# A state-space layer with a mixture of experts on 8 cores: the state of the prefix as a weighted sum over tokens, and the sequence cut at 10 chunks

## The chip, the cores and the metric

The kernel runs on the 8 cores of one Trainium2 chip. Each core has five engines with a queue of instructions of its own: PE (TensorE) multiplies matrices into PSUM, DVE (VectorE), ACT (ScalarE) and POOL (GpSimd) work on tiles of 128 partitions, SP issues DMAs. They meet at semaphores alone. The metric is the device time of the slowest core, in microseconds (us). The cores exchange nothing.

## The reference

```
xi, res = split(x @ W_in)                       # x: 4 sequences, 4096 tokens, 1024
xi = silu(causal_conv4(xi) + conv_b)            # 2048 channels
Bm, Cm = split(xi @ W_xproj)                    # 16 states each
delta = softplus(xi @ W_dt + b_dt);  A = -exp(A_log)
# for each token, over 16 states n and 2048 channels:
h = h * exp(delta * A[n]) + delta * Bm[n] * xi
y = sum_n(h * Cm[n])
...
x = layernorm(x + ((y + xi * D_param) * silu(res)) @ W_out)
x = layernorm(x + experts(x))                   # top 2 of 16, and 2 shared
```

The recurrence over h couples all tokens of a sequence. Everything else is done token by token, apart from the convolution's reach of three tokens back.

## The kernel before

Two cores share a sequence. It is cut into 16 chunks of TA = 256 tokens. The even core (role 0, `Plan(SPLIT, 0)`) computes chunks 0 to 10 whole. The odd core (role 1, `Plan(NCH, SPLIT)`) needs the state h at the end of chunk 10, and computes it itself: for chunks 0 to 10, its prefix, it makes all that h depends on (input projection, convolution, silu, B, delta, the scan) and no y; chunks 11 to 15 are its own and computed whole. After this front comes a tail on the core's own tokens: output projection, norm, routing, experts and the second norm, in tiles of 128 tokens (22 on an even core, 10 on an odd one). Both roles are in one program, behind a branch; names end in a or b after the role.

A chunk has 8 pairs of channel tiles (2 x 128 channels), and a pair has 16 states n. One item i is a pair and a state: q = i // 16, n = i % 16, and NU = 128 items make a chunk. R0 = 128 x (prefix chunks) is the first item of an own chunk. The steps g = i + 128 set the order by hand: in each step every engine's loop does its part of item i (`scan` at L854 to L861 on VectorE, `make_decay` at L744 to L750 on ScalarE, one item ahead, `make_dbu` at L391 to L398 on POOL, four ahead), and the table `tasks_at` adds the dense work (xi, cv, bc, dt, rs) of the chunk after it: TensorE in its step, ScalarE's evictions LAG = 3 steps later, the sigmoid of silu behind them in four further instructions, and VectorE's products `mul_sig` (L848) and `make_du` (L841) in steps that the list `pl.mul` fixes. Of these, the xi and cv tasks stand in the first half of a chunk alone.

For a prefix item this is done:
- ScalarE: `make_decay` writes exp(delta * A[n]) for 255 columns of each half to one of two PSUM banks (the first column stays 0). `put_first` (L759) writes the first column of four items' dBu, `keep_two` (L767) copies the last column of two items' h to `carry`.
- POOL: `make_dbu` writes delta * u * B[n], 2 x 255 columns, to one of RB = 8 buffers. Once a pair, `make_first` (L421, L424, L431) makes `first`, the first columns of its 16 states, from the previous chunk's carry. Now and then POOL starts a DMA that converts weights for the tail (L447).
- VectorE: `scan` runs the recurrence over 2 x 256 columns and writes h to `ym`.

Once a pair, ScalarE copies delta to PSUM (`copy_delta`, L734) for `make_du`, and makes the decay over the first token (`first_decay`, L697); `log_delta` (L689) is the logarithm of softplus. In an own chunk VectorE and POOL also multiply h by C[n] (`make_ym`, L872 and L409), TensorE sums the 16 states (L615), VectorE applies the gate (`gate`, L881), and the carry is copied item by item (L774).

## Time and profile before

| | us |
|---|---|
| median of 3 runs | 3868.91 (3866.13 to 3874.27) |
| the profiled run | 3863.82 |
| its span, slowest core (7) | 3862.3 |
| even cores | 3689.1 to 3696.4 |
| odd cores | 3857.0 to 3862.3 |
| core 7, VectorE busy | 3048.6 (79%) |
| core 7, POOL busy | 3014.7 (78%) |
| core 7, ScalarE busy | 2549.6 (66%) |
| core 7, TensorE busy | 2171.6 (56%) |

A core's span runs from its first to its last instruction. A record's length holds the time in which its result is still on the way, so that records of one engine overlap by a little: how long an instruction holds its engine is read from one start to the next. The busy shares of the whole span mix the front and the tail, so the stages are looked at apart.

### The profile page before, as it was taken

The page shows a single profiled execution, that of the slowest core. Times are in us where ns is not written, and L with a number is a line of the kernel's source. Part 1 is how long each engine was busy: PE and PEld are TensorE (multiplying, and loading weights), DVE is VectorE, ACT ScalarE, POOL GpSimd, SP SyncE. Part 2 cuts the span into 40 slices and gives each one's busy share as a digit, 9 for nine tenths or more (in the row PEclk, how much of TensorE's full clock was granted, in tenths as well). Part 3 has the DMA queues.
Part 4 walks back from the last instruction along what each step waited for, and adds up shares of the span by engine and source line. Part 5 has one row for each costly group of instructions (what it writes and reads, how often), then busy time and mean ns, then how long its engine had stood idle before and what let it go on. Part 6 is the DMA issues. An engine that isn't in the chain of part 4 may idle for free.

```text
span 3862.3 us, 64930 instructions; the slowest of 8 cores (3689.1 to 3862.3 us)
## 1 busy us (share of the span) xinstructions
PE 2171.6 (56%) x11415; PEld 1313.2 (34%) x11415; DVE 3048.6 (79%) x3383; ACT 2549.6 (66%) x6071; POOL 3014.7 (78%) x2841
## 2 busy tenths in 40 slices
PE   0024443445344354444434488988888887486792
PEld 0013332323233232323323355545454433133341
DVE  0006699999999999999999999999999999455225
ACT  0027687979888797988879787877778666121122
POOL 1007799999999999999999999999999999202342
PEclk9567776767676676867667698999999899788996
DMA  8994654544446454532423433424243320532855
GB/s 107 120 169 131 132 143 123 145 127 127 137 121 151 118 147 121 145 109 87 126 94 110 124 106 97 133 76 154 82 142 88 89 75 12 174 91 104 316 221 207
DMA packets 149261, 490.56 MB, mean 127 GB/s; under 512 B 25233, under 2 KB 74385, under 8 KB 124075
## 3 DMA queue, kind: packets, MB, share of 16 engines
q1 hardware_dynamic: 133643, 371.77, 30.8%
q0 software_dynamic: 15200, 114.53, 15.6%
q14 instruction: 316, 2.59, 0.3%
q8 instruction: 102, 1.67, 0.2%
HBM read 538.18 MB, written 104.95 MB: 167 GB/s over the span
## 4 chain that ended last, share of the span: by engine, by line
issue 25%; DVE 18%; PE 16%; ACT 14%; POOL 11%; another core or an unknown queue 6%; DMA 6%; DVEq 1%; SPq 1%; ACTq 1%; POOLq 0%
POOL dBub L398 9%; DVE ymb L861 9%; PE PP L615 5%; ACT PP L750 5%; DVE PP L861 3%; PE PP L1475 3%; PE PP L602 2%; PE PP L574 2%; ACT carryb L767 1%; DVE ymb L872 1%; DMA accb<-Ws_f 1%; ACT dBub L759 1%; DMA wdt1b<-Wd_bf 1%; PE PP L1068 1%
## 5 line engine op out<-in xcount | busy, mean ns | idle before, releaser
L861 DVE TENSOR_TENSOR_SCAN ymb<-PP,dBub 128x512 f32<-128x512 f32 x1408 | 1631.1, 1211 | 77.0 <-ACT PP L750 28.4
L615 PE MATMUL PP<-ymb,sid128b 128*128 128x512 f32 x1280 | 646.6, 627 | 165.0 <-DVE ymb L872 49.1
L861 DVE TENSOR_TENSOR_SCAN PP<-PP,dBub 128x512 f32<-128x512 f32 x440 | 533.3, 1220 | 12.8 <-DVE ymb L872 0.9
L615 PEld LDWEIGHTS PP<-ymb,sid128b 128*128 128x128 f32 x1280 | 226.3, 197 | 423.1 <-issue 416.3
L750 ACT ACTIVATE PP<-d0b,negAb 128x510 f32<-128x510 f32 x352 | 241.4, 686 | 99.1 <-DVE ymb L861 51.7
L750 ACT ACTIVATE PP<-d1b,negAb 128x510 f32<-128x510 f32 x352 | 241.3, 685 | 94.8 <-DVE ymb L861 46.8
L750 ACT ACTIVATE PP<-d2b,negAb 128x510 f32<-128x510 f32 x336 | 230.3, 686 | 88.0 <-DVE ymb L861 49.3
L750 ACT ACTIVATE PP<-d4b,negAb 128x510 f32<-128x510 f32 x336 | 230.2, 685 | 88.1 <-DVE ymb L861 45.2
L585 PE MATMUL PP<-xirawb,wcv1b 128*128 128x256 bf16 x512 | 104.5, 373 | 324.6 <-ACT xirawb L651 281.3
L750 ACT ACTIVATE PP<-d3b,negAb 128x510 f32<-128x510 f32 x336 | 230.1, 685 | 82.8 <-DVE ymb L861 43.7
L750 ACT ACTIVATE PP<-d5b,negAb 128x510 f32<-128x510 f32 x336 | 230.2, 685 | 82.0 <-DVE ymb L861 39.7
L421 POOL TENSOR_TENSOR fpartb<-e0b,carryb 128x32 f32<-128x32 f32 x128 | 32.3, 252 | 285.4 <-DMA b00b<-b_hbm 285.4
L585 PE MATMUL PP<-xirawb,wcv0b 128*128 128x256 bf16 x512 | 76.9, 299 | 233.4 <-DMA wcv0b<-cv_bf 122.6
L602 PE MATMUL PP<-xib0b,wdt1b 128*128 128x256 bf16 x1056 | 136.2, 291 | 95.2 <-DMA wdt1b<-Wd_bf 29.2
L585 PEld LDWEIGHTS PP<-xirawb,wcv1b 128*128 128x128 bf16 x512 | 60.4, 126 | 370.5 <-issue 351.4
L602 PE MATMUL PP<-xib1b,wdt0b 128*128 128x256 bf16 x1056 | 142.4, 299 | 62.4 <-ACT d3b L676 19.2
L602 PE MATMUL PP<-xib1b,wdt1b 128*128 128x256 bf16 x992 | 126.4, 289 | 79.0 <-ACT d1b L676 29.5
L1037 POOL DMA_INDIRECT ids_hbm<-tokidb,posib x20 | 19.4, 971 | 189.6 <-DVE posib L1320 185.3
L602 PE MATMUL PP<-xib0b,wdt0b 128*128 128x256 bf16 x992 | 129.9, 294 | 50.9 <-ACT d1b L676 15.5
L602 PEld LDWEIGHTS PP<-xib0b,wdt1b 128*128 128x128 bf16 x1056 | 108.7, 104 | 129.9 <-issue 111.3
L574 PE MATMUL PP<-xb0b,wx0b 128*128 128x256 bf16 x464 | 73.1, 325 | 130.3 <-DMA wx0b<-Wi_bf 80.3
L602 PEld LDWEIGHTS PP<-xib1b,wdt0b 128*128 128x128 bf16 x1056 | 111.5, 107 | 102.6 <-issue 81.2
(474 smaller groups left out, 7236.9 us busy)
## 6 DMA issues: line engine op xcount, KB each, us to landing
wdt0b<-Wd_bf SPq DMA_DIRECT2D x64, 1024.0 KB, 5.8
wdt1b<-Wd_bf SPq DMA_DIRECT2D x64, 1024.0 KB, 6.3
Wr_bf<-Wr_f POOLq DMA_DIRECT2D x32, 1024.0 KB, 9.5
wx0b<-Wi_bf SPq DMA_DIRECT2D x56, 512.0 KB, 4.0
wx1b<-Wi_bf SPq DMA_DIRECT2D x56, 512.0 KB, 4.2
wx2b<-Wi_bf SPq DMA_DIRECT2D x56, 512.0 KB, 4.2
...
```

The lines of the kernel that those rows point to most:

```text
L398: ge.tensor_tensor(rest(dBu[i % RB]), rest(du[q % 2][:]), bcl[n][:, 1:TA].rearrange("p (o t) -> p o t", o=1).broadcast_to([128, 2, TA - 1] ...
L574: mm = te.matmul(b[:, c * TA:(c + 1) * TA], wx[j % NX][:, (c * 8 + q) * 128:(c * 8 + q + 1) * 128], xb[k % 2][:, q * TA:(q + 1) * TA], sta ...
L585: mm = te.matmul(b[:, c * TA:(c + 1) * TA], wcv[j % NCV][:, (c * 4 + tap) * 128:(c * 4 + tap + 1) * 128], xr3[:, 2 * p + c, tap:tap + TA], ...
L602: mm = te.matmul(b[:, c * TA:(c + 1) * TA], wdt[j % NDT][:, (c * CT + q) * 128:(c * CT + q + 1) * 128], xib[k % 2][:, q * TA:(q + 1) * TA] ...
L615: mm = te.matmul(yP, sid128[:], ym[i % RY], start=(n == 0), stop=(n == NST - 1))
L750: se.activation(out=rest(decay[i % 2]), in_=rest(d_b[q % RD][:]), func=AF.Exp, scale=negA[:, n:n + 1]).then_inc(s_dA, 1)
L759: se.activation(out=dBuA[:, 4 * (g % 2) * UW:4 * (g % 2 + 1) * UW].rearrange("p (a c t) -> p a c t", c=2, t=TA)[:, :, :, 0], in_=first[q % ...
L767: se.activation(out=carry[:, c:c + 4].rearrange("p (a c) -> p a c", c=2), in_=ymA[:, w * UW:(w + 2) * UW].rearrange("p (a c t) -> p a c t" ...
L861: ve.tensor_tensor_scan(out=h_at(i), data0=decay[i % 2], data1=dBu[i % RB], initial=0.0, op0=ALU.mult, op1=ALU.add).then_inc(s_scan, 1)
L872: ve.tensor_tensor(half(ym[i % RY]), half(h_at(i)), bcl[i % NST][:, TA:].rearrange("p (o t) -> p o t", o=1).broadcast_to([128, 2, TA]), AL ...
L1068: mm = te.matmul(pb[2 * (i % 2) + 1], gch[:, ct * TA + (i % 2) * 128:ct * TA + (i % 2) * 128 + 128], tl["wout"][:, ct * D + 512:ct * D + 1 ...
L1475: mm = te.matmul(pb[PAIR[n % 3] + h], tl[f"bT{n % 3}"][:, q * 128:(q + 1) * 128], tl[f"we{b % 3}"][:, q * D + h * 512:q * D + (h + 1) * 51 ...
```

## The change

The cut moves from chunk 11 to chunk 10 (`SPLIT`): an odd core has 10 prefix chunks and 6 of its own (12 token tiles in the tail), an even one 10 chunks (20 tiles). The code of own chunks and of the tail is otherwise as before.

In the prefix only the state at the end of a chunk is wanted. It is exp(A S) times the state at its start plus the sum over tokens of w * delta * u * B, where S is the sum of delta over the chunk and w = exp(A * (sum of delta over all later tokens)). The host therefore turns the order of the tokens around inside each prefix chunk of an odd core, so that the sum over later tokens is a running sum; the convolution's taps and its three halo columns are mirrored. An item of the prefix is now done like this:
- VectorE: once a pair two running sums of delta (`tensor_tensor_scan` with ones, 256 columns each) to `suf`. Per item two `tensor_tensor_reduce`, one for each half, of 256 columns: they multiply the weights in PSUM with dBu, write the products back over the weights, and add them up, from `first` as the start value, into `carry` (`reduce`). For the four states of `WIDE_N` VectorE first multiplies the weights with du (`spread`), and the sums take B in dBu's place.
- ScalarE: `make_weight` writes w, 2 x 256 columns, to one of three PSUM banks, two items ahead of VectorE in place of one. The carry copies and `put_first` are gone. `put_delta` takes the logarithm straight to PSUM in place of `log_delta` and `copy_delta`. `span_decay` makes exp(A S) in place of `first_decay`. The convolution's eviction and clamp stay on ScalarE.
- POOL: 12 products per pair, not 16; `make_keep`, one product in place of three, makes the start values.

Loads on SP's queue keep their places; a load of B for a state of `WIDE_N` now waits for VectorE's sums in place of POOL's product, and the loads of B's first column (`load_b0`) are gone from the prefix.

```diff
-SPLIT = 11
+SPLIT = 10
...
+WIDE_N = (3, 7, 11, 15)
...
+        def used(e, i):
+            if i < R0:
+                e.wait_ge(s_red, i + 1)
+            else:
+                e.wait_ge(s_scan, i - R0 + 1)
...
+                a = pl.db[i]
+                if a >= RB:
+                    used(ge, ITEM[a - RB])
+                if i < R0:
+                    ge.tensor_tensor(half(dBu[a % RB]), half(du[q % 2][:]),
+                                     bcl[n][:, 0:TA].rearrange("p (o t) -> p o t", o=1).broadcast_to([128, 2, TA]),
+                                     ALU.mult).then_inc(s_dbu, 1)
+                    return
+                ge.tensor_tensor(rest(dBu[a % RB]), rest(du[q % 2][:]),
...
+            def make_keep(q):
+                ge.wait_ge(s_dp, q + 1)
+                if q >= 8:
+                    ge.wait_ge(s_red, NST * (q - 7))
+                if q >= 2:
+                    ge.wait_ge(s_red, NST * (q - 1))
+                ge.tensor_tensor(first[q % 2][:], e0[:, (q % RD) * 32:(q % RD + 1) * 32],
+                                 carry[:, (q % 8) * 32:(q % 8 + 1) * 32], ALU.mult).then_inc(s_first, 1)
+
...
+            def put_delta(key):
+                q = key[1]
+                ev_wait(se, ("dt", q // 8, q % 8))
+                slot_wait(se, key)
+                se.activation(out=hP[pl.mslot[key]], in_=d_b[q % RD][:], func=AF.Ln, bias=1.0).then_inc(s_dc, 1)
+
+            def span_decay(q):
+                se.wait_ge(s_suf, 2 * q + 2)
+                if q >= RD:
+                    se.wait_ge(s_first, q - RD + 1)
+                for c in range(2):
+                    ins = se.activation(out=pairs(e0[:, (q % RD) * 32:(q % RD + 1) * 32])[:, :, c],
+                                        in_=negA[:], func=AF.Exp,
+                                        scale=late(suf[q % 2])[:, c, TA:TA + 1])
+                ins.then_inc(s_dp, 1)
+
+            def make_weight(i):
+                q, n = i // NST, i % NST
+                if n == 0:
+                    se.wait_ge(s_suf, 2 * q + 2)
+                if i >= 3:
+                    se.wait_ge(s_red, i - 2)
+                se.activation(out=half(wide[i % 3]), in_=late(suf[q % 2])[:, :, 0:TA], func=AF.Exp,
+                              scale=negA[:, n:n + 1]).then_inc(s_dA, 1)
...
             def make_decay(i):
                 q, n = i // NST, i % NST
+                if i < R0:
+                    return make_weight(i)
...
                 ve.wait_ge(s_mul, pl.sig[("cv", q // 8, q % 8)] + 1)
                 ve.wait_ge(s_dc, q + 1)
+                if q < 8 * PK:
+                    if q >= 2:
+                        ve.wait_ge(s_dA, NST * (q - 1))
+                        ve.wait_ge(s_dp, q - 1)
+                    for c in range(2):
+                        ve.tensor_tensor_scan(out=late(suf[q % 2])[:, c, 1:TA + 1], data0=ones,
+                                              data1=hP[pl.mslot[key]][:, c * TA:(c + 1) * TA], initial=0.0,
+                                              op0=ALU.mult, op1=ALU.add).then_inc(s_suf, 1)
                 if q >= 2:
-                    ve.wait_ge(s_dbu, NST * (q - 1))
+                    i = NST * (q - 1) - 1
+                    ve.wait_ge(s_dbu, pl.db[i] + (0 if i < R0 and i % NST in WIDE_N else 1))
                     ve.wait_ge(s_first, q - 1)
+                    if i < R0:
+                        ve.wait_ge(s_red, i + 1)
                 ve.tensor_tensor(du[q % 2][:], hP[pl.mslot[key]], u_b[q % RU][:], ALU.mult).then_inc(s_du, 1)
 
...
+            def spread(i):
+                ve.wait_ge(s_dA, i + 1)
+                ve.wait_ge(s_du, i // NST + 1)
+                ve.tensor_tensor(wide[i % 3], wide[i % 3], du[i // NST % 2][:], ALU.mult).then_inc(s_wd, 1)
+
+            def reduce(i):
+                q, n = i // NST, i % NST
+                b = wide[i % 3]
+                if n in WIDE_N:
+                    ve.wait_ge(s_bc[n], 16 * (i // NU + 1))
+                    ve.wait_ge(s_wd, pl.wd[i] + 1)
+                else:
+                    ve.wait_ge(s_dbu, pl.db[i] + 1)
+                    ve.wait_ge(s_dA, i + 1)
+                if n == 0:
+                    ve.wait_ge(s_first, q + 1)
+                for c in range(2):
+                    s = slice(c * TA, (c + 1) * TA)
+                    other = bcl[n][:, 0:TA] if n in WIDE_N else dBu[pl.db[i] % RB][:, s]
+                    ins = ve.tensor_tensor_reduce(out=b[:, s], in0=b[:, s], in1=other, scale=1.0,
+                                                  scalar=first[q % 2][:, 2 * n + c:2 * n + c + 1],
+                                                  op0=ALU.mult, op1=ALU.add,
+                                                  accum_out=carry[:, 2 * (i % NU) + c:2 * (i % NU) + c + 1])
+                ins.then_inc(s_red, 1)
+
...
-                if i >= 0:
+                if i == R0 and R0:
+                    ve.wait_ge(s_red, R0)
+                    for b in range(2):
+                        ins = ve.memset(half(decay[b])[:, :, 0:1], 0.0)
+                    ins.then_inc(s_edge, 1)
+                if 0 <= i < R0 and n not in WIDE_N:
+                    reduce(i)
+                if 0 <= i < R0 and n in WIDE_N:
+                    spread(i)
+                    reduce(i)
+                if i >= R0:
                     scan(i)
                 j = i - 2
                 if j >= R0 and j % NST not in POOL_N:
...
         m["xtok"] = xt
-        m["x_f"] = cc(x[b].reshape(NCH, TA, DT, 128).transpose(0, 3, 2, 1)).reshape(NCH, 128, DT * TA)
+        xc = x[b].reshape(NCH, TA, DT, 128).copy()
+        if j:
```

The order in which VectorE's instructions stand in the prefix, across one step with a sigmoid product (`u`) and one with `du`, before:

```order
L848 TENSOR_TENSOR u8b<-PP,u8b 128x512
L861 SCALAR_TENSOR_TENSOR ymb<-PP,dBub 128x512 x8
L848 TENSOR_TENSOR u9b<-PP,u9b 128x512
L861 SCALAR_TENSOR_TENSOR ymb<-PP,dBub 128x512 x3
L841 TENSOR_TENSOR du0b<-PP,u2b 128x512
```

and after, from the wide state 7 to the running sums and du (a scan is printed as SCALAR_TENSOR_TENSOR, a sum as ISA with the products and carry as outputs, and what follows it under ISA with one column is a second instruction of the same call):

```order
L996 ISA carryb 128x1
L980 TENSOR_TENSOR PP<-PP,du0b 128x512
L996 ISA PP,carryb<-PP,bcl7b,first0b 128x256
L996 ISA carryb 128x1
L996 ISA PP,carryb<-PP,bcl7b,first0b 128x256
L996 ISA carryb 128x1
L996 ISA PP,carryb<-PP,dBub,first0b 128x256
L996 ISA carryb 128x1
L996 ISA PP,carryb<-PP,dBub,first0b 128x256
L996 ISA carryb 128x1
L956 SCALAR_TENSOR_TENSOR ymb<-ymb,PP 128x256 x2
L965 TENSOR_TENSOR du1b<-PP,u5b 128x512
```

Each scan has become two sums of half its columns with an instruction of one column behind each, and a wide state has a product ahead of them.

ScalarE's order in the prefix, at the step in which a pair's delta is handed over, before:

```order
L676 ACTIVATE d3b<-PP,coltb 128x256 x2
L741 ACTIVATE xib1b<-u9b 128x512
L750 ACTIVATE PP<-d5b,negAb 128x2x255
L689 ACTIVATE d3b<-d3b 128x512
L750 ACTIVATE PP<-d5b,negAb 128x2x255
L767 ACTIVATE carryb<-ymb 128x4
L734 ACTIVATE PP<-d0b 128x512
L661 ACTIVATE u10b<-PP,coltb 128x256 x2
L697 ACTIVATE e0b<-negAb,d3b 128x16 x2
L750 ACTIVATE PP<-d5b,negAb 128x2x255
```

and after:

```order
L749 ACTIVATE d3b<-PP,coltb 128x256 x2
L841 ACTIVATE xib0b<-u9b 128x512
L797 ACTIVATE PP<-ymb,negAb 128x512 x2
L779 ACTIVATE PP<-d0b 128x512
L726 ACTIVATE u10b<-PP,coltb 128x256 x2
L797 ACTIVATE PP<-ymb,negAb 128x512
L786 ACTIVATE e0b<-negAb,ymb 128x16 x2
```

The copies to carry and the logarithm of its own (L689) are gone from between the exponentials; what VectorE waits for at `du`, the write of delta to PSUM, stands behind the weight of a later item.

## Rows read from the trace of the kernel before

**Rows 1.** View of the cores: span, mean granted clock.
```profile
core 6: 3690.7 us, clock 0.911
core 7: 3862.3 us, clock 0.790
```

**Rows 2.** Views of L861 and L881, core 7: durations in ns, first and last start.
```profile
L861 DVE TENSOR_TENSOR_SCAN ymb<-PP,dBub x1408: 1196/1214/1226, 315.2 to 2195.6; 128x512 f32<-128x512 f32 x176
L861 DVE TENSOR_TENSOR_SCAN PP<-PP,dBub x440: 1203/1221/1232, 2196.7 to 3310.2; 128x512 f32<-128x512 f32 x147
...
L881 DVE TENSOR_TENSOR g0b<-PP,sres3b x7: 672/673/692, 2316.2 to 3314.3; 128x512 bf16<-128x512 f32 x7
```

**Rows 3.** The same two views, core 6.
```profile
L861 DVE TENSOR_TENSOR_SCAN PP<-PP,dBua x968: 1203/1221/1232, 284.2 to 2765.8; 128x512 f32<-128x512 f32 x194
...
L881 DVE TENSOR_TENSOR g0a<-PP,sres3a x15: 672/674/692, 407.9 to 2770.0; 128x512 bf16<-128x512 f32 x15
```

**Rows 4.** Windows, core 7: length, busy us of PE, PEld, DVE, ACT, POOL, PEclk.
```profile
1512.00:1597.50 85.50, 45.91 (x280) 32.38 (x280) 79.08 (x73) 78.24 (x185) 84.37 (x81) 0.76 0.66 167
1597.50:1683.00 85.50, 27.89 (x184) 20.46 (x184) 80.68 (x74) 66.75 (x158) 83.07 (x79) 0.65 0.40 103
```

**Rows 5.** Timeline of VectorE, core 7, prefix: start us, length us, instructions.
```profile
1499.42 13.68 DVE L861 TENSOR_TENSOR_SCAN ymb<-PP,dBub 128x512 f32<-128x512 f32 x12
1513.61 0.69 DVE L841 TENSOR_TENSOR du0b<-PP,u8b 128x512 f32<-128x512 f32 x1 [0.51 <-ACT PP L734]
1514.27 4.58 DVE L861 TENSOR_TENSOR_SCAN ymb<-PP,dBub 128x512 f32<-128x512 f32 x4
```

**Rows 6.** Timeline of POOL, core 7, prefix.
```profile
1499.09 1.27 POOL L398 TENSOR_TENSOR dBub<-du1b,bcl0b 128x510 f32<-128x510 f32 x1
1500.31 1.27 POOL L398 TENSOR_TENSOR dBub<-du1b,bcl1b 128x510 f32<-128x510 f32 x1
...
1517.94 0.24 POOL L421 TENSOR_TENSOR fpartb<-e0b,carryb 128x32 f32<-128x32 f32 x1
```

**Rows 7.** View of waits, core 7, 500 to 2190 us: total, times, longest.
```profile
DVE du0b L841 <- ACT PP L734: 19.4, 37, 0.9
...
DVE u5b L848 <- ACT PP L728: 2.8, 7, 0.7
```

**Rows 8.** Timeline of ScalarE, core 7, prefix.
```profile
1530.07 0.20 ACT L759 ACTIVATE dBub<-first0b 128x8 f32<-128x8 f32 x1
1530.16 0.19 ACT L767 ACTIVATE carryb<-ymb 128x4 f32<-128x4 f32 x1
...
1531.59 0.62 ACT L689 ACTIVATE d0b<-d0b 128x512 f32<-128x512 f32 x1
1532.11 0.68 ACT L750 ACTIVATE PP<-d2b,negAb 128x510 f32<-128x510 f32 x1
```

**Rows 9.** Timeline of VectorE, core 7, own chunks.
```profile
2404.23 0.67 DVE L872 TENSOR_TENSOR ymb<-PP,bcl3b 128x512 f32<-128x512 f32 x1
2404.82 0.68 DVE L851 TENSOR_TENSOR sres3b<-PP,sres3b 128x512 f32<-128x512 f32 x1
```

**Rows 10.** Groups of VectorE, core 7, tail: busy us and mean ns behind the bar.
```profile
L1524 DVE SCALAR_TENSOR_TENSOR accb<-ys0b,gateb,accb 128x1024 f32<-128x1024 f32 x4 | 5.1, 1284 | 11.6 <-DMA ys0b<-y_hbm,yrowb 11.6
...
L1185 DVE TENSOR_TENSOR r1b<-PP,xt1b 128x1024 f32<-128x1024 f32 x2 | 2.5, 1226 | 10.9 <-PE PP L1068 10.9
```

**Rows 11.** View of line L830, core 7.
```profile
L830 DVE TENSOR_SCALAR diagDb<-sid128b,coltb x16: 281/282/311, 17.0 to 19.9; 128x128 f32<-128x128 f32 x16
```

**Rows 12.** Timeline of VectorE, core 7, tail.
```profile
3401.58 0.15 DVE L1250 TENSOR_SCALAR nmxb<-mmb 128x1 f32<-128x1 f32 x1
3401.65 0.23 DVE L1251 SCALAR_TENSOR_TENSOR tmpb<-lgb,mmb,tconb 128x16 f32<-128x16 f32 x1
...
3799.42 1.28 DVE L1524 SCALAR_TENSOR_TENSOR accb<-ys0b,gateb,accb 128x1024 f32<-128x1024 f32 x1 [11.65 <-DMA ys0b<-y_hbm,yrowb]
3800.82 1.28 DVE L1528 SCALAR_TENSOR_TENSOR accb<-ys0b,gateb,accb 128x1024 f32<-128x1024 f32 x1
```

More of the change, by code:

```diff
@@ L104, in __init__ @@
         self.r0 = pk * NU
+        self.db, self.wd, self.ea = [], [], {}
+        a = w = 0
+        for i in range(self.n):
+            self.db.append(a)
+            self.wd.append(w)
+            if i < self.r0 and i % NST in WIDE_N:
+                w += 1
+            else:
+                a += 1
+        for key in sorted(self.use, key=self.use.get):
+            self.ea[key] = len(self.ea) + 1
+        self.order = sorted(self.use, key=self.use.get)
         self.cd, self.cp = [], []
@@ L324, in program @@
         carry = sf("carry", [128, 2 * NU], F32)
+        suf = [ymA[:, i * 2 * (TA + 1):(i + 1) * 2 * (TA + 1)] for i in range(2)]
+        ones = ymA[:, 4 * (TA + 1):4 * (TA + 1) + TA]
         cvb_c = colt[:, 0:CT]
@@ L794, in act_front @@
                         sig_out(key)
+                if g >= 1:
+                    for key in pl.mul[g - 1]:
+                        if key[0] == "du" and key[1] < 8 * PK:
+                            span_decay(key[1])
                 if g >= LAG:
@@ L800, in act_front @@
                     for kind, tk, p, part in pl.at[g - LAG - 1]:
-                        if part and kind == "dt":
+                        if part and kind == "dt" and tk >= PK:
                             log_delta((kind, tk, p))
@@ L821, in dve_front @@
         def dve_front(ve):
-            ve.memset(xr3[:, :, 0:3], 0.0).then_inc(s_halo, 1)
-            for b in range(2):
-                ve.memset(half(decay[b])[:, :, 0:1], 0.0)
+            if R0:
+                ve.memset(xr3[:, :, TA + 3:TA + 6], 0.0).then_inc(s_halo, 1)
+                ve.memset(ones, 1.0)
+                for b in range(2):
+                    ve.memset(late(suf[b])[:, :, 0:1], 0.0)
+            else:
+                ve.memset(xr3[:, :, 0:3], 0.0).then_inc(s_halo, 1)
+                for b in range(2):
+                    ve.memset(half(decay[b])[:, :, 0:1], 0.0)
             ve.memset(kcol[:], CLAMP)
```

173 lines of the change are left out of this document (104 added, 69 removed).

## The prediction

> **What bounds the kernel now.** The view of the cores comes first: the odd cores, which run 11 prefix chunks and then 5 of their own, end at 3862.3 us, the even cores, with 11 own chunks, at 3690.7 us [rows 1]. So the time is that of an odd core as long as it keeps more than 171.6 us on the even ones.
>
> The view of one line then cuts an odd core into stages. Its first scan starts at 315.2, the first scan of its own chunks at 2196.7, its last gate at 3314.3 [rows 2]. A prefix chunk is (2196.7 - 315.2) / 11 = 171.0 us, or 21.4 us for each of its 8 pairs; an own chunk (3315 - 2196.7) / 5 = 223.6 us; the tail 3862.3 - 3315 = 547 us. On core 6 the front runs from 284.2 to 2770.7 [rows 3], 226 us a chunk, and the tail is 920 us for 22 token tiles against 547 us for 10: 31.1 us a tile.
>
> Inside a prefix chunk two engines are full. By windows of half a chunk (4 pairs, 85.5 us) POOL is busy 84.4 and 83.1 us, VectorE 79.1 and 80.7, ScalarE 78.2 and 66.8 [rows 4]. The timeline shows why: each scan holds VectorE for 1.14 us (12 of them in 13.68 us, the last 1.21 long), a product 0.66 [rows 5]; each input product holds POOL for 1.22 [rows 6]. A pair is thus 16 x 1.22 = 19.5 us on POOL, with the start values and a cast beside it, and 16 x 1.14 + 1.3 = 19.5 us on VectorE. VectorE is idle for 11.2 us in 8 pairs, 1.4 a pair, mostly at the two products of a pair that need ScalarE's sigmoid or delta: 0.51 us before the first [rows 5], 0.4 to 0.5 on average by the view of waits [rows 7].
>
> **The split.** An odd core loses one prefix chunk of 171.0 us and gains an own one of 223.6 and two tiles, 62.2. With p for the new prefix chunk its span is 315.2 + 10p + 6 x 223.6 + 547.3 + 62.2 = 2266.3 + 10p. It equals today's 3862.3 at p = 159.6, which is 19.95 us a pair. The even cores go to about 284 + 10 x 226 + 858 = 3402 and bound nothing. So the split costs 125 us by itself, and the new prefix has to give back 1.4 us of every 21.4 to break even.
>
> **What goes from a prefix pair.** 16 scans, 18.2 us of VectorE. On POOL 4 of 16 products and 2 of 3 small ones: 12 x 1.22 + 0.2 = 14.8 us, so POOL no longer binds; but that gains nothing unless VectorE gets shorter too. On ScalarE 8 carry copies and 4 start values at about 0.10 each and one logarithm at 0.52 [rows 8]: 1.7 us, leaving 19.6 - 1.7 = 17.9 in the first half of a chunk and 15.0 in the second. The weights cost what the decays cost (512 columns for 510).
>
> **What comes, on VectorE.** 32 multiply-and-sum instructions of 256 columns a pair. None stands in the trace of before, so I build one from its nearest rows. A product of 512 columns with one operand in PSUM holds the engine 0.59 us from start to start [rows 9]; 1024 columns take 1.226 us where 512 take 0.69 [rows 5, 10], 1.04 ns a column, so 256 fewer leave 0.33. It reads its start value through a per-partition operand: the tail's instruction with such an operand takes 1.284 us, the one without 1.226 [rows 10], 0.06 more, and this is not hidden when they queue: 16 with 128 columns start between 17.0 and 19.9, 0.20 apart and 0.28 long [rows 11], the same overlap of 0.08 as without. And in the built program each of the 2,560 is followed by an instruction of one column that writes the sum to carry (the VectorE excerpt of the changed program above shows it). An undisturbed one-column instruction delays the next by 0.07 us (3401.58 to 3401.65) [rows 12]. I take 0.33 + 0.06 + 0.07 = 0.46 us. Bounds: 0.33, if operand and write are both hidden, and 0.66, if the write waits until the result is out (0.69 - 0.27 + 0.06 = 0.48 us), then starts 0.11 later, as a dependent instruction does (1.28 long, 1.40 to the next) [rows 12], and takes 0.07.
>
> The other VectorE items of a pair: 4 wide products, each waited for by its own sums, 0.69 + 0.11 = 0.80, together 3.2; 2 running sums of delta over 256 columns, a scan taking twice a product's time per column (1.14 against 0.59 for 512), so 0.59 each, 1.2; the two products that stay, 1.3. In all 32 x 0.46 + 5.7 = 20.4 us.
>
> Waits: ScalarE may start weight i+2 once the sums of i-1 are done, then does the sigmoid or the delta that VectorE wants behind the sums of i. ScalarE's part (0.62 + 0.59 + two hand-overs of 0.1) is unchanged, but it now hides behind 2 x 0.46 = 0.92 us instead of a scan of 1.14: 0.2 more on each of two waits. So 1.4 + 0.4 = 1.8, and a pair is 22.2 us, a chunk 177.6: longer than today's 171.0.
>
> **Sum.** 2266.3 + 1776 = 4042 us of span; the profiled run lay 1.5 above its span and the median of before 5.1 above that run: about **4049 us**, 4.7% slower.
>
> **Against the skill.** Rows show a product of 0.67 us whose successor starts after 0.59 [rows 9]. The Trainium skill ("VectorE: DVE Perf Modes", The DRAIN you can't avoid) says that the next op does not start until the pipe is empty, and its rules for authors say to keep the op count small. By that rule 16 scans for 70 instructions is the wrong trade. The rows contradict it for plain instructions, by 0.08 us each; whether the sum-writing instruction obeys it no row of before shows. The same page (Two Vector instructions with no wait between them) states that an op which also writes its accumulator is two instructions, which the built program bears out.
>
> **Rivals.**
> - The write is held (25%). If sum and write run one after the other without overlap, 0.48 + 0.07 = 0.55 us: 17.6 + 5.7 + 1.6 = 24.9 a pair, 4265 us. With the full dependent wait, 0.66: 21.1 + 5.7 + 1.0 = 27.8, 4497 us. For it: a result that stands in the engine must be complete before it is written. Against it: the engine overlaps everything else that no semaphore holds. This is what the skill's drain rule would give.
> - One of the two extras is hidden (10%). At 0.39 to 0.40 us the pair is 12.6 + 5.7 + 2.0 = 20.3 to 20.5, 3900 to 3915 us: still slower, because of the split.
> - Faster than before: both extras are hidden and an instruction costs 0.33 to 0.36 (6%). At 0.33 VectorE needs 10.6 + 5.7 = 16.3 plus 2.3 of waits, and in the first half of a chunk ScalarE's 17.9 with its waits is as long: about 19 a pair, 2266 + 1520 + 7 = 3793 us. It decides at (19.95 - 2.0 - 5.7) / 32 = 0.38 us. Between, within 0.2% of before, lie 3%. The spacing of 0.20 us [rows 11] speaks against it.
> - ScalarE becomes the bound anywhere else: it would have to grow from 17.9 to 22; I give it no share.
>
> **Chances.** Forecast (0.43 to 0.50 us, 3970 to 4130 us) 56%; held 25%; one hidden 10%; faster 6%; same 3%. A difference under about 0.2% cannot be told from none. The range of 3890 to 4270 us holds the forecast, the hidden case and the cheaper half of the held one. Faster 0.06, same 0.03, slower 0.91.
>
> **What would show it.** In the changed kernel: odd cores slowest, even ones near 3400; sums on VectorE 0.46 us per instruction pair, with a separate record of one column; VectorE idle under 2 us a pair; POOL busy near 15 of 22 us and ScalarE 16 to 18; own chunks still 224 us and the odd tail 609. The forecast is wrong if a sum and its write hold VectorE less than 0.38 us, or if ScalarE is what VectorE waits for in most steps.

## The result and the profile after

The changed kernel takes 4017.97 us (median of 4 runs, 3964.30 to 4051.38) against 3869.77 (median of 4 runs of the kernel before). In some runs of either kernel one core or more shows a lower granted clock and takes longer, and the ratios leave the worst of these out: 1.034 times the time before, interval 1.024 to 1.044. A second set of 5 runs has a median of 3964.7 us (3950.6 to 4052.2) and a ratio of 1.019, interval 1.005 to 1.034. The forecast was 4049 us, within 3890 to 4270. Direction and range held, but not all of the steps did, and the cores show why.

The view of the cores, changed kernel, profiled run (4019.25 us):

```profile
core 1: 3939.8 us, clock 0.818
core 2: 3410.2 us, clock 0.907
...
core 7: 4017.7 us, clock 0.765
```

Of the odd cores, 1, 3 and 5 end within 5 us of each other near 3938, and core 7 alone at 4017.7, at the lowest mean granted clock. Against 3861.0 of core 1 before, core 1 is 1.020 times as long. I read the steps on core 1 and come to core 7 at the end.

In this trace a multiply-and-sum (below: a sum) is recorded as CUSTOM_DVE_ANT_0, and the one-column write behind it as DVE_READ_ACCUMULATOR2_ANT. First sum of the prefix, first own scan and last gate of core 1 (count, ns shortest/median/longest, first and last start), which answer to [rows 2]:

```profile
L996 DVE DVE_READ_ACCUMULATOR2_ANT carryb<- x2560: 134/143/151, 311.5 to 2024.5; 128x1 f32 x197
L996 DVE CUSTOM_DVE_ANT_0 PP<-PP,dBub,first0b x960: 481/489/497, 311.1 to 2004.3; 128x256 f32<-128x256 f32 x192
```

```profile
L1007 DVE TENSOR_TENSOR_SCAN PP<-PP,dBub x528: 1204/1221/1232, 2025.9 to 3362.0; 128x512 f32<-128x512 f32 x176
```

```profile
L1025 DVE TENSOR_TENSOR g2b<-PP,sres5b x8: 672/672/691, 2200.7 to 3366.1; 128x512 bf16<-128x512 f32 x8
```

A prefix chunk is (2025.9 - 311.1) / 10 = 171.5 us, 21.4 a pair, the price of a pair before; 177.6 a chunk was forecast. The average is the same, the parts are not. In the first half of a chunk, where the sigmoid products stand (two a pair), a pair took 22.4 us before (`du` at 1365.46 and 1387.86 us, core 7) and takes 23.2 now (1384.11 and 1407.29, core 1). In the second half it took 19.6 (1455.00 and 1474.56) and takes 19.1 (1453.17 and 1472.29). Both averages also hold one wait of some 24 us in the first chunk, which the forecast of 177.6 did not have and the 171.0 of before had. At that time TensorE stands for 26 us until weights (wdt1b) arrive by DMA, in either kernel. By the view of waits of VectorE over the prefix, before on core 7 and after on core 1 (us, times, longest):

```profile
DVE ymb L861 <- ACT carryb L767: 26.0, 7, 24.1
```

```profile
DVE PP L996 <- ACT PP L797: 23.7, 1, 23.7
```

An own chunk is (3366.8 - 2025.9) / 6 = 223.5, as forecast. The tail is 3939.8 - 3366.8 = 573 us, where 609.5 was forecast. An even core (core 2) ends at 3410.2; about 3402 was forecast.

The timeline of VectorE in the prefix, core 1 (start, length, both in us), answers to [rows 5]:

```profile
1505.55 0.49 DVE L996 CUSTOM_DVE_ANT_0 PP<-PP,dBub,first1b 128x256 f32<-128x256 f32 x1
1505.96 0.15 DVE L996 DVE_READ_ACCUMULATOR2_ANT carryb<- 128x1 f32 x1
1505.96 0.74 DVE L980 TENSOR_TENSOR PP<-PP,du1b 128x512 f32<-128x512 f32 x1
1506.84 0.49 DVE L996 CUSTOM_DVE_ANT_0 PP<-PP,bcl7b,first1b 128x256 f32<-128x256 f32 x1
...
1508.46 0.15 DVE L996 DVE_READ_ACCUMULATOR2_ANT carryb<- 128x1 f32 x1
1509.34 1.26 DVE L956 TENSOR_TENSOR_SCAN ymb<-ymb,PP 128x256 f32<-128x256 f32 x2 [0.73 <-ACT PP L779]
1510.52 0.67 DVE L965 TENSOR_TENSOR du0b<-PP,u8b 128x512 f32<-128x512 f32 x1
1511.10 0.48 DVE L996 CUSTOM_DVE_ANT_0 PP<-PP,dBub,first1b 128x256 f32<-128x256 f32 x1
1511.50 0.14 DVE L996 DVE_READ_ACCUMULATOR2_ANT carryb<- 128x1 f32 x1
1511.50 0.49 DVE L996 CUSTOM_DVE_ANT_0 PP<-PP,dBub,first1b 128x256 f32<-128x256 f32 x1
1511.91 0.14 DVE L996 DVE_READ_ACCUMULATOR2_ANT carryb<- 128x1 f32 x1
```

A sum is 0.49 us long and its successor starts after 0.40 (1505.55 to 1505.96; 0.404 on average). The one-column write of the sum is there, 0.15 long, but the next full-width instruction starts at the same instant as it does. Only where VectorE then has to wait does the write stand alone (1508.46), with its 0.15 us ahead of the wait. The product of a wide state holds VectorE 0.88 us (1505.96 to 1506.84), the two running sums 1.18 (1509.34 to 1510.52). Before them it waits 0.73 us for delta.

The windows of the prefix, core 1 (columns as in [rows 4]), and the view of what VectorE waits for:

```profile
500.00:1900.00 1400.00, 615.14 (x3864) 441.60 (x3865) 1229.51 (x4771) 1092.89 (x1947) 1012.53 (x896) 0.71 0.47 129
```

```profile
DVE ymb L956 <- ACT PP L779: 49.5, 66, 1.1
DVE u9b L972 <- ACT PP L826: 10.1, 6, 1.7
```

In 1400 us, 65.3 pairs, VectorE is idle for 170.5, or 2.6 us a pair. Of these 0.6 are the gaps of 0.14 behind the four wide products (1505.96 + 0.74 to 1506.84), which the forecast had in the products' price; the other 2.0 are waits for ScalarE, 1.8 forecast. POOL is busy 15.5 us a pair and ScalarE 16.7, as forecast (15 of 22, 16 to 18). Delta costs 49.5 / 66 = 0.75 us a pair, against 0.5 before; the sigmoid 10.1 / 6 = 1.7 at its worst (u9b) and 81.5 / 67 = 1.2 over all pairs, against 22.8 / 66 = 0.35 in the same window of core 1 before. The forecast let each of the two grow by 0.2.

### The profile page after: what moved, and what is told of

It is laid out like the page before. It is cut to its first block, busy times and chain, and to the rows that moved or that the text cites. A ratio compares the mean times of both kernels' runs of the same rounds, so it can differ in the third digit from the quotient of the medians.

```text
span 4017.7 us, 66617 instructions; the slowest of 8 cores (3410.2 to 4017.7 us)
## 1 busy us (share of the span) xinstructions
PE 2510.9 (62%) x12069; PEld 1467.1 (37%) x12069; DVE 3047.4 (76%) x7904; ACT 2473.7 (62%) x5159; POOL 2661.0 (66%) x2417
## 4 chain that ended last, share of the span: by engine, by line
PE 34%; DVE 25%; issue 19%; ACT 8%; DMA 5%; another core or an unknown queue 4%; POOL 3%; DVEq 1%; ACTq 0%; SPq 0%; POOLq 0%
PE PP L683 13%; DVE PP L996 10%; PE PP L1631 5%; DVE carryb L996 5%; PE PP L642 4%; PE PP L670 4%; DVE PP L980 4%; ACT PP L797 3%; DVE PP L1007 2%; POOL dBub L444 2%; DMA wx0b<-Wi_bf 1%; PE PP L1258 1%; PE PP L688 1%; ACT PP L826 1%
## 5 line engine op out<-in xcount | busy, mean ns | idle before, releaser
L797 ACT ACTIVATE PP<-ymb,negAb 128x512 f32<-128x512 f32 x1280 | 874.9, 687 | 310.8 <-DVE carryb L996 273.8
L683 PE MATMUL PP<-ymb,sid128b 128*128 128x512 f32 x1536 | 854.7, 690 | 112.5 <-DVE g2b L1025 27.7
L1007 DVE TENSOR_TENSOR_SCAN PP<-PP,dBub 128x512 f32<-128x512 f32 x528 | 640.1, 1221 | 20.7 <-ACT PP L854 7.1
L683 PEld LDWEIGHTS PP<-ymb,sid128b 128*128 128x128 f32 x1536 | 307.8, 218 | 442.3 <-issue 432.9
L996 DVE CUSTOM_DVE_ANT_0 PP<-PP,dBub,first1b 128x256 f32<-128x256 f32 x960 | 408.5, 489 | 23.0 <-ACT PP L797 23.0
L996 DVE CUSTOM_DVE_ANT_0 PP<-PP,dBub,first0b 128x256 f32<-128x256 f32 x960 | 408.7, 488 | 9.1 <-POOL dBub L440 9.0
L996 DVE DVE_READ_ACCUMULATOR2_ANT carryb<- 128x1 f32 x2560 | 364.9, 143 | 0.0
L463 POOL TENSOR_TENSOR first0b<-e0b,carryb 128x32 f32<-128x32 f32 x40 | 10.1, 251 | 535.0 <-ACT e0b L786 535.0
L670 PE MATMUL PP<-xib1b,wdt0b 128*128 128x256 bf16 x1056 | 145.1, 303 | 59.4 <-ACT d3b L749 22.2
L1007 DVE TENSOR_TENSOR_SCAN hS1b<-PP,dBub 128x512 f32<-128x512 f32 x120 | 144.8, 1207 | 22.5 <-ACT carryb L874 22.4
L463 POOL TENSOR_TENSOR first1b<-e0b,carryb 128x32 f32<-128x32 f32 x40 | 10.1, 252 | 221.6 <-ACT e0b L786 221.6
L1007 DVE TENSOR_TENSOR_SCAN hS0b<-PP,dBub 128x512 f32<-128x512 f32 x120 | 144.7, 1206 | 13.3 <-ACT carryb L874 13.3
L956 DVE TENSOR_TENSOR_SCAN ymb<-ymb,PP 128x256 f32<-128x256 f32 x160 | 101.2, 674 | 69.4 <-ACT PP L779 69.4
```

Of the source, the lines that this page charges most:

```text
L670: mm = te.matmul(b[:, c * TA:(c + 1) * TA], wdt[j % NDT][:, (c * CT + q) * 128:(c * CT + q + 1) * 128], xib[k % 2][:, q * TA:(q + 1) * TA] ...
L683: mm = te.matmul(yP, sid128[:], ym[i % RY], start=(n == 0), stop=(n == NST - 1))
L797: se.activation(out=half(wide[i % 3]), in_=late(suf[q % 2])[:, :, 0:TA], func=AF.Exp, scale=negA[:, n:n + 1]).then_inc(s_dA, 1)
L956: ve.tensor_tensor_scan(out=late(suf[q % 2])[:, c, 1:TA + 1], data0=ones, data1=hP[pl.mslot[key]][:, c * TA:(c + 1) * TA], initial=0.0, op ...
L996: ins = ve.tensor_tensor_reduce(out=b[:, s], in0=b[:, s], in1=other, scale=1.0, scalar=first[q % 2][:, 2 * n + c:2 * n + c + 1], op0=ALU.m ...
L1007: ve.tensor_tensor_scan(out=h_at(i), data0=decay[i % 2], data1=dBu[pl.db[i] % RB], initial=0.0, op0=ALU.mult, op1=ALU.add).then_inc(s_scan, 1)
```

## The experiments

### The two halves of the change, one at a time

`e1` is the changed kernel with the cut back at 11, `e2` the kernel before with the cut at 10.

```diff
 e1, in the changed kernel        e2, in the kernel before
-SPLIT = 10                      -SPLIT = 11
+SPLIT = 11                      +SPLIT = 10
```

e1:

> The changed kernel with the cut back at chunk 11: the new prefix alone. Theory (a prefix pair costs 21.3 us in the new form as in the old, so all of the loss on an undisturbed odd core is the split's): odd cores at 315 + 11 x 171 + 5 x 223.6 + 547 = 3861 us of span, ratio 0.998 to 1.002. Rival 1, the price on record (22.2 us a pair): 315 + 11 x 177.6 + 1118 + 547 = 3934. Rival 2 (the lower granted clock of one odd core belongs to the new prefix): three odd cores near 3861 and one some 40 to 80 us longer, at about 0.75 in the view of the cores.

e2:

> The kernel before with the cut at chunk 10: the split alone. Theory: odd cores at 315 + 10 x 171 + 6 x 223.6 + 573 = 3940 us of span, as the changed kernel's undisturbed ones, with the tail at 13 us for each further tile. Rival 1, the tail on record (31.1 us a tile): 3976. Rival 2 (the split, with more own chunks that overlap less evenly, brings the lower granted clock): one odd core at 3980 to 4020 here too; if the new prefix brings it, all four odd cores lie within 10 us.

The first own scan of core 1 in e1, and the last prefix and first own scan in e2:

```profile
L1007 DVE TENSOR_TENSOR_SCAN PP<-PP,dBub x440: 1203/1221/1232, 2195.0 to 3309.8; 128x512 f32<-128x512 f32 x147
```

```profile
L861 DVE TENSOR_TENSOR_SCAN ymb<-PP,dBub x1280: 1196/1214/1225, 311.6 to 2022.7; 128x512 f32<-128x512 f32 x183
L861 DVE TENSOR_TENSOR_SCAN PP<-PP,dBub x528: 1203/1221/1232, 2023.8 to 3360.2; 128x512 f32<-128x512 f32 x176
```

e1 took 3869.1 us (median of 10 runs), 0.998 times the kernel before (0.994 to 1.002), its odd cores 3849 to 3865 in the profiled run, none of them set apart (its rival 2). With its first sum at 317.0, a pair is (2195.0 - 317.0) / 88 = 21.3 us. So the new prefix by itself changes the time by nothing that the measurement can tell. The price of 22.2 us (3934) is refuted.

In the profiled run of e2 the old prefix gives (2023.8 - 311.6) / 80 = 21.4 us a pair and odd cores 1, 5 and 7 end at 3937.5, 3941.2 and 3934.7: the changed kernel's figures. The whole loss on these cores is the split's, and the new prefix gives back none of it. The tail's rival (31.1 us a tile, 3976) falls too. The time of the slowest core says the same: 4012.9 us (median of 6 runs, 3963.3 to 4040.7), 1.038 times the kernel before (1.026 to 1.051), against 1.034 of the changed kernel.

Rival 2 of e2 came true as well. Core 3 of the profiled run ended at 3961.6, and in the other five runs the slowest odd core, core 1, 5 or 7, ended at 4008.7 to 4038.9. In all 15 runs of a kernel cut at 10 (the changed kernel's 9 and these 6) the slowest odd core ended at 3949 us or later. Of the 13 runs of the kernel before on e2's chip six had all odd cores at 3877 or below. So the long odd core comes without the new prefix, and with the cut at 10 it comes more often.

### What a sum costs, taken apart

e3 gives each sum a constant start value, e4 has a plain product in its place.

```diff
 e3
-  scalar=first[q % 2][:, 2 * n + c:2 * n + c + 1],
+  scalar=0.0,
 e4
-  ins = ve.tensor_tensor_reduce(out=b[:, s], in0=b[:, s], in1=other, scale=1.0,
-                                scalar=first[q % 2][:, 2 * n + c:2 * n + c + 1],
-                                op0=ALU.mult, op1=ALU.add,
-                                accum_out=carry[:, 2 * (i % NU) + c:2 * (i % NU) + c + 1])
+  ins = ve.tensor_tensor(b[:, s], b[:, s], other, ALU.mult)
```

e3:

> The changed kernel with the constant 0.0 as start value of each sum in place of the per-partition operand from first; the state carried from chunk to chunk is left out by this. Theory (the operand's 0.06 us is paid on each of 32 sums of a pair): sums start 0.34 us apart in place of 0.40, VectorE needs 16.9 us a pair and waits take back part of the 1.9, since ScalarE needs 16.6: a pair at 19.4 to 20.5, odd cores at 3790 to 3880 us. Rival (the operand is hidden, the 0.07 over a plain product is the write's): 0.40 apart, odd cores as in the changed kernel, 3938.

e4:

> The changed kernel with a plain product of 256 columns in place of each multiply-and-sum; neither sum nor start value is made, so the state is left out. Theory (the write of the sum is hidden already): products start 0.33 to 0.34 us apart, as in the run with a constant start value, and the times of the two agree within 10 us. Rival (the write costs part of it): this one is shorter than the run with the constant by 80 x 32 x the write's price, 25 us for each 0.01 us.

Timelines of VectorE, core 1, e3 and then e4:

```profile
1511.20 0.42 DVE L996 CUSTOM_DVE_ANT_0 PP<-PP,dBub 128x256 f32<-128x256 f32 x1
1511.54 0.14 DVE L996 DVE_READ_ACCUMULATOR2_ANT carryb<- 128x1 f32 x1
1511.54 0.47 DVE L996 CUSTOM_DVE_ANT_0 PP<-PP,dBub 128x256 f32<-128x256 f32 x1
1511.92 0.14 DVE L996 DVE_READ_ACCUMULATOR2_ANT carryb<- 128x1 f32 x1
1511.92 0.47 DVE L996 CUSTOM_DVE_ANT_0 PP<-PP,dBub 128x256 f32<-128x256 f32 x1
```

```profile
1516.50 2.08 DVE L996 TENSOR_TENSOR PP<-PP,dBub 128x256 f32<-128x256 f32 x6
1518.55 0.70 DVE L980 TENSOR_TENSOR PP<-PP,du0b 128x512 f32<-128x512 f32 x1
1519.36 0.77 DVE L996 TENSOR_TENSOR PP<-PP,bcl15b 128x256 f32<-128x256 f32 x2
```

Plain products start 0.33 us apart ((2.08 - 0.43) / 5, one being 0.43 long), just as built up in the prediction from 512-column rows. In e3 the first sum behind a product holds the engine 0.34 us (1511.20 to 1511.54), and each that has the write of its forerunner beside it 0.38 (1511.54 to 1511.92). So the write is not quite free: 0.04 to 0.05 us. In the changed kernel the first one, which has no write beside it, already holds it 0.40 (1511.10 to 1511.50) and the next, with both, 0.41. The per-partition operand alone (0.40 against 0.34) thus costs the 0.06 us that [rows 10] gave, with some luck, since the two instructions there differ also in that one reads PSUM and the other does not. The write beside it adds next to nothing: **the two extras lie on top of each other, and do not add up.** That was my error, 0.13 for 0.07.

A pair fell to (1967.8 - 312.0) / 80 = 20.7 us in e3 and to (1880.8 - 311.8) / 80 = 19.6 in e4; odd cores ended at 3882 to 3904 and 3795 to 3823 in the profiled runs (3905.9 and 3824.7 us; a second run of e3 took 3984.5). In e3 the 26 sums with a write beside them lost 0.022 each and the 6 behind a product 0.06, 0.9 us in all, of which the waits took back 0.2. The expectation (0.06 each) and its 3790 to 3880 for the odd cores missed, since only 0.022 go while the write stays. In e4, 32 x 0.074 and 4 x 0.08 (a wide product behind a plain one holds 0.80, 1518.55 to 1519.36) are 2.7 us, of which VectorE's waits took back 0.9. That the two would agree within 10 us was wrong, and the rival has it: 87 us lie between the two on core 5, of the 80 x 32 x 0.05 = 128 that the write would be without waits. Even with neither write nor operand the time, 3825 us in its one run, is only 1.1% below that of the kernel before (3866 on the same chip).

### Where VectorE's time could come back

A wide state costs VectorE 0.88 us and spares POOL 1.22, and POOL now has room. And on ScalarE the operand that VectorE waits for stands behind the weight of item i+2, which itself waits for VectorE's sums. The next four kernels keep the cut at 11, where the new prefix starts from 21.3 us a pair.

```diff
 e5
-WIDE_N = (3, 7, 11, 15)
+WIDE_N = (7, 15)
 e7
-WIDE_N = (3, 7, 11, 15)
+WIDE_N = ()
 e8, on ScalarE (e9: this and WIDE_N = (7, 15))
-                if 0 <= i and i + 2 < R0:
-                    make_decay(i + 2)
...
                 for key in pl.mul[g]:
                     if key[0] == "du":
                         copy_delta(key)
                     else:
                         sig_out(key)
+                if 0 <= i and i + 2 < R0:
+                    make_decay(i + 2)
```

e5:

> The new prefix at cut 11 with two wide states (7, 15) in place of four. Theory (VectorE sets the prefix; a wide state costs it the 0.88 us of its extra product, and POOL has room): a pair goes from 21.3 to 21.3 - 2 x 0.88 = 19.6 us, POOL to 14 x 1.22 + 1 = 18.1; a chunk is 157 us, odd cores end at 315 + 11 x 157 + 1118 + 547 = 3707, the time is 3705 to 3720. Rival 1 (the spare time of VectorE becomes a wait for ScalarE or POOL): half of it comes back, a pair at 20.5, odd cores at 3784. Rival 2 (something that the forms of the prefix share sets 171 us): no change, 3862.

e7:

> The new prefix at cut 11 with no wide state: POOL makes all 16 products. Theory (POOL sets it again, at 16 x 1.22 + 1.0 for the start values and a cast = 20.5 us a pair, VectorE would need 17.8): a chunk of 164 us, odd cores at 3784. Rival (VectorE sets it here too): 17.8 us a pair, 142 a chunk, odd cores at 3547 and the even ones the slowest, at 3690 to 3697.

e8:

> The new prefix at cut 11 with four wide states and one change of order on ScalarE: in the prefix the product's operand that VectorE waits for (delta or the sigmoid, written to PSUM) is made ahead of the weight of item i+2 and not behind it. Theory (VectorE's waits of 2.5 us a pair come from that order): some 1.5 us a pair go, a chunk is 171.2 - 12 = 159 us, odd cores at 3730. Rival 1 (the wait moves to the weight, which now comes later): less than 0.3 us a pair, odd cores at 3835 or above. Rival 2: VectorE's sums and ScalarE's weights then run in step and ScalarE's 17.9 us are nearly full: 19.5 a pair, 3696 to 3700 for odd and even cores alike.

e9:

> Both: two wide states and the operand ahead of the weight, at cut 11. Theory: VectorE would need 17.8 + 1.0 us of waits = 18.8 a pair less the 1.5, POOL 18.1, so POOL and ScalarE (17.9 in the first half of a chunk) set it at 18.1 to 18.8: a chunk of 148, odd cores at 3610, so that the even cores, at 3690, set the time: 3693 to 3700. Rival: the two savings are the same one, a pair stays at 19.6 and the odd cores at 3707.

Windows of 500 to 1900 us on core 1, e7 and then e8:

```profile
500.00:1900.00 1400.00, 645.46 (x4099) 464.46 (x4097) 1142.26 (x4726) 1141.51 (x2054) 1395.14 (x1213) 0.70 0.51 133
```

```profile
500.00:1900.00 1400.00, 648.46 (x4164) 468.12 (x4163) 1313.07 (x5136) 1164.19 (x2093) 1087.20 (x961) 0.72 0.51 135
```

| | wide states | order on ScalarE | us a pair | odd cores, us | time, ratio to before |
|---|---|---|---|---|---|
| e1 | 4 | old | 21.3 | 3849 to 3865 | 0.998 (0.994 to 1.002) |
| e5 | 2 | old | 20.5 | 3784 to 3798 | 0.980 (0.978 to 0.983) |
| e7 | 0 | old | 20.4 | 3780 to 3790 | 0.979, one run |
| e8 | 4 | new | 19.9 | 3736 to 3759 | 0.966 (0.963 to 0.968) |
| e11 | 3 | new | 19.6 | 3701 to 3714 | 0.963, one run |
| e9 | 2 | new | 19.1 | 3673 to 3727 | 0.968, one run |

(A pair is the stretch from the first sum to the first own scan on core 1, by 88. The odd cores are those of the profiled run. Three ratios come from the shortest run alone: 3719.6 us of e11 against 3864 on its chip, 3792.0 of e7 and 3750.7 of e9 against 3874 on theirs. The other runs took longer: 3807 to 3879 us in e11, 3870 in e7, 3779 to 3828 in e9.)

In e5 half of the saving was lost again, as its rival 1 had it (3784 expected, 3784 to 3798 measured): 2 x 0.88 go, but VectorE's wait for the sigmoid rises to 116.8 us in 72 times, 1.6 a pair against 1.2, and it now waits for weights too. In e7 POOL is busy 1395 of 1400 us, and a pair stands at its 20.4 (20.5 expected); the rival of 17.8 falls. With the new order (e8) VectorE waits no more for delta, and for the sigmoid half as much:

```profile
DVE u1b L972 <- ACT PP L826: 6.7, 6, 1.4
DVE u9b L972 <- ACT PP L826: 6.4, 6, 1.1
```

VectorE is busy 1313 of 1400 us, and 1.5 us a pair are gone for two lines that moved, as expected. The odd cores at 3736 to 3759 refute rival 1 (3835) and rival 2 (level with the even cores at 3700). In e9 odd cores fall below the even ones:

```profile
core 4: 3699.3 us, clock 0.902
core 5: 3672.5 us, clock 0.817
core 6: 3721.0 us, clock 0.898
core 7: 3677.0 us, clock 0.810
```

A pair took 19.1 us, between the two expectations (18.1 to 18.8 and 19.6), and the time of 3693 to 3700 was missed. The cores left out above, 0 to 3, are disturbed in this run: for a part of it their granted clock stands at 0.81 (core 0 from 3190 to 3280 us, core 2 from 534 to 674), of which more below. But cores 4 and 6 are not, and they end at 3699 and 3721, where the even cores, with the same code, end at 3689 to 3696 in the kernel before. A shorter prefix lays more of the odd tails over the even ones. In e11 below the experts take 405 us on core 0 (3164.3 to 3569.4) and 402 on core 2, against 379 and 377 on the same cores before; core 4, with an odd tail over its own just as long, takes 376 against 380. So the overlap as the cause is argued from the order in time and not shown, and core 4 does not bear it out; no run took the overlap away.

### Is it the order or the form, and the best version

```diff
 e10, in the kernel before, on ScalarE
-                if i >= 0 and i + 1 < NN:
+                if i >= 0 and i + 1 < NN and i + 1 >= R0:
                     make_decay(i + 1)
...
                         sig_out(key)
+                if i >= 0 and i + 1 < R0:
+                    make_decay(i + 1)
 e11, in e8
-WIDE_N = (3, 7, 11, 15)
+WIDE_N = (5, 10, 15)
```

e10:

> The kernel before (scans in the prefix, cut 11) with the same change of order on ScalarE in its prefix: the operand that VectorE waits for ahead of the decay of item i+1. Theory (the old prefix has POOL at 20.5 to 20.9 of 21.4 us and only 1.4 us of waits on VectorE a pair, so the order is worth little there; the gain of the run with the order changed belongs to the new form, whose POOL is free): at most 0.4 us a pair, odd cores at 3825 to 3862, ratio 0.990 to 1.000. Rival 1 (the order binds both forms): 1.4 us a pair goes here too, 3740. Rival 2 (with one decay ahead, the scan then waits for its decay): slower, 0.3 us on each of 2 a pair, 3915.

e11:

> The new prefix at cut 11 with the operand ahead of the weight and three wide states (5, 10, 15), between the runs with four (19.9 us a pair) and two (19.2). Theory: 19.5 us a pair, first own scan at 315 + 88 x 19.5 = 2031, odd cores near 3705, as late as the even ones, which are lengthened by the overlap of the tails to 3700 to 3725: 3715 to 3735, the shortest of all. Rival (the tails' overlap takes back what the prefix gives, as with two wide states): 3745 to 3755, no better than with four.

e12 is the changed kernel once more:

> The changed kernel itself, once more. Theory: odd cores whose granted clock stays at 0.80 to 0.83 end at 3935 to 3942 us in every run, 1.019 times the odd cores of before; cores beyond 3960 have a lower granted clock or a longer wait for the experts' gathers in the tail. Rival (the longer core belongs to the change): core 7 is the long one again.

The scans of e10, core 7:

```profile
L863 DVE TENSOR_TENSOR_SCAN ymb<-PP,dBub x1408: 1196/1223/1226, 315.8 to 2174.8; 128x512 f32<-128x512 f32 x176
L863 DVE TENSOR_TENSOR_SCAN PP<-PP,dBub x440: 1204/1221/1232, 2176.0 to 3289.6; 128x512 f32<-128x512 f32 x147
```

e10: 3848.1 us (median of 10 runs), ratio 0.992 (0.987 to 0.997), a pair (2176.0 - 315.8) / 88 = 21.1 us instead of 21.4. VectorE's waits for delta are gone there too, but POOL, busy for 1360 of 1400 us in the kernel before, leaves only 0.2 us a pair. The same two lines are worth 3.2% in the new form, 0.8% in the old: what the new form brings is room on POOL, and it pays only once VectorE's waits and products are cut.

e11 has the shortest single run of all, 3719.6 us, with even and odd cores level at 3689 to 3718 and 3701 to 3714, as expected (3715 to 3735). Over its four runs, 3719.6 to 3878.9, the ratio is 0.987 (0.971 to 1.004), so that it beats the kernel before is not settled. The best version that the runs establish is e8, 3.4% below the kernel before.

e12: in the profiled run cores 1, 3 and 7 end at 3934.0, 3932.7 and 3945.2, core 5 at 3963.2, at a clock of 0.810. Cores in the band of 0.80 to 0.83 thus end at 3933 to 3963 and not at 3935 to 3942; core 5's longer experts stage is read below. Core 7 is not the long one again, so that rival falls in its letter, but in all five runs one core is, and it is core 5 each time.

## Why the prediction came out as it did

**The split** was right as a mechanism: e2 shows that it costs 76 us of span on an odd core that is not disturbed (3937.5 for 3861.0 on core 1). The prediction's own sum makes it 3976.3 - 3862.3 = 114; the 125 in its text is a slip (11 times 11.4, not 10 times). Own chunks held (223.5); the tail did not. The windows of the tail on core 7 before (25 blocks of tokens in the experts, 50 activations of ScalarE) and on core 1 after (27 blocks, 54 activations), in both from the output projection to the routing, then the experts, then the combination:

```profile
3331.00:3529.00 198.00, 145.51 (x711) 63.75 (x709) 97.06 (x358) 41.02 (x60) 19.42 (x20) 0.83 0.39 118
3550.00:3789.00 239.00, 205.22 (x1198) 102.52 (x1196) 61.24 (x50) 51.20 (x50) 89.18 (x90) 0.95 0.69 256
3789.00:3862.30 73.30, 0.00 (x0) 0.00 (x0) 47.41 (x100) 16.40 (x30) 20.55 (x20) 0.51 0.65 227
```

```profile
3381.00:3597.00 216.00, 169.52 (x853) 74.99 (x851) 114.76 (x428) 49.35 (x72) 23.30 (x24) 0.87 0.36 119
3619.00:3855.00 236.00, 219.16 (x1294) 109.91 (x1292) 66.13 (x54) 55.24 (x54) 97.11 (x98) 0.97 0.69 272
3855.00:3939.80 84.80, 0.00 (x0) 0.00 (x0) 56.99 (x120) 19.72 (x36) 23.46 (x24) 0.51 0.67 234
```

Two tiles cost 18 us in the first stage, 11 in the last and nothing in the experts, where TensorE is busy 219 us in place of 205, inside 236 and 239 us. What the two further blocks took up were waits for gathered tokens, here the longest within the stage, by the view of line L1460 on core 7 before and then of L1616 on core 1 after (idle us, times):

```profile
  DMA xg2b<-x_hbm,idt0b: 7.7, 1
  DMA xg0b<-x_hbm,idt3b: 5.1, 2
```

```profile
  DMA xg0b<-x_hbm,idt3b: 3.8, 1
```

Why the waits shrank by as much as the work grew, no run shows.

The failed step is "31.1 us a tile", a slope drawn between an even tail of 22 tiles and an odd one of 10. Between 10 and 12 tiles on an odd core the two cost 26 us together, 36 less than in the sum.

**The sum's price** was 0.46 us and is 0.404. Its parts were right (0.33 plain, 0.06 operand) or near (0.04 to 0.05 for the write, 0.07 forecast); adding them was wrong. Minus 1.8 us a pair. It makes the rival "one of the two extras is hidden" (10%) the case that happened, in its mechanism. Its own time, 3900 to 3915, was too low, since the other terms of a pair cost more: **wide products** 0.88 us for 0.80 (plus 0.3 a pair; the wait of the sums for their product had been counted, the write beside the product not); **waits** for ScalarE 2.0 for 1.8 (plus 0.2), where delta grew as forecast and the sigmoid by 0.9 in place of 0.2; the write that stands alone ahead of each of the two waits, 2 x 0.15, which was left out; and the one wait of 24 us in the first chunk, 0.3 on each of 80 pairs, left out too. Together 21.5 for 22.2 by these rounded terms, 21.4 measured. So it is chance that the two prefixes come out equal: the new one's costs and savings are of different kinds.

**Sum of the misses**: 10 chunks x 6.1 = 61 us, tail 36, start of the front 4: 4042 - 101 = 3941 of span, and core 1 has 3939.8.

**What made 4049 look good** is core 7. The windows of one own chunk, core 1 and then core 7, changed kernel:

```profile
2474.00:2698.00 224.00, 195.10 (x875) 110.36 (x874) 216.39 (x247) 171.18 (x440) 210.54 (x192) 0.95 0.36 107
```

```profile
2026.00:2250.00 224.00, 193.52 (x893) 111.90 (x891) 217.45 (x248) 177.90 (x456) 210.46 (x192) 0.95 0.39 120
2474.00:2698.00 224.00, 213.37 (x822) 118.26 (x821) 209.23 (x239) 164.21 (x424) 201.64 (x182) 0.80 0.35 104
```

Up to 2250 us the two cores ran alike, TensorE busy 194 of 224 us at a mean granted clock of 0.95 of the full 2.4 GHz. Then core 7's fell to 0.80, though its work was the same. Shorter windows show a third level, neither 2.4 nor 1.2 GHz: 0.81 of the full clock, here on core 7 and then on core 4:

```profile
2232.00:2366.00 134.00, 119.81 (x563) 67.56 (x561) 131.24 (x150) 107.72 (x278) 127.76 (x117) 1.00 0.41 122
2470.00:2600.00 130.00, 129.10 (x515) 72.16 (x513) 120.63 (x138) 100.93 (x260) 118.14 (x106) 0.81 0.37 115
```

```profile
530.00:660.00 130.00, 130.00 (x535) 74.06 (x533) 120.74 (x138) 99.97 (x257) 118.12 (x110) 0.81 0.58 147
```

It comes to the two cores of a sequence together. Cores 4 and 5 have it again and again up to some 1950 us, and are back at a mean of 0.95 from 2092 us on; cores 6 and 7 have it from 2387 us on; cores 0 and 1 only between 406 and 566 us. What it costs hangs on the stage. Core 5 had it in its prefix, where TensorE is busy 112 of 226 us, and lost nothing (3935.8). Core 4 had it in own chunks and ended 69 us later than core 2; core 7 had it in its own chunks and its tail. There core 7's TensorE became busy 213 of 224 us, and VectorE waits at the gates for the sum over states, which it does not on core 1 (view of waits, core 7, 2474 to 3140 us):

```profile
DVE g2b L1025 <- PE PP L683: 4.6, 4, 2.1
```

Core 7 lost 38 us up to its last scan (3399.7 for 3362.0) and 40 in the tail: 78 us, most of the 101 that the sum had too much. So the forecast's figure came near by luck, by two errors that cancel: the lower clock was no term of it. On an odd core that is not disturbed the change costs 2.0%; on the metric, the slowest core, it costs 1.9% to 3.4%, since one odd core was longer in every run.

**The held-write rival** (25%) did not happen: a sum is 0.49 us long, and the next starts after 0.40. The Trainium skill ("VectorE: DVE Perf Modes", The DRAIN you can't avoid) says that the next op does not start until the pipe is empty, and adds at the end of the same paragraph that a next op which is not held starts earlier. The prediction took the first half alone; the trace agrees with the addition. The same page's statement that an op which writes its accumulator is two instructions (Two Vector instructions with no wait between them) agrees with the trace, 2560 records of 143 ns beside 2560 sums; only the second one starts together with what follows it.

**Rivals** "faster" and "ScalarE becomes the bound" did not happen. The faster one's numbers hold nearly: at 0.33 us (e4) cores 1, 5 and 7 end at 3795 to 3802, with 3793 in the rival (a pair of 19.6 us for 19 and a tail that is 36 shorter cancel there); at 0.382 us (e3), its point of decision, the same cores end at 3882 to 3887, 0.5% above the kernel before. ScalarE had no share in the chances as the bound, and it isn't; what it does set is the moment at which two operands a pair arrive, and that was worth 1.5 us a pair (e8), nearly as much as the whole price of operand and write (1.8, e4), on which the prediction spent its argument.

Open: why a pair of cores gets the lower clock (4017.7, clock 0.765), why one odd core has a longer experts stage (core 5 of e12, waits of 3 to 6 us each for gathers, at 3963.2), and why these come in every run at cut 10. Both come with the old prefix too (e2: core 5 at 4010.6 us with 0.780, core 3 at 3961.6 with 0.807), and in the kernel before a core 7 of 3904.8 us and 0.771 was seen; no run was made that turns either on or off.
